# The last unit's left and right sides made for four batches at once in place of two

## The chip, the cores and the metric

The kernel runs on the 8 cores of one Trainium2 chip, which share no work: every core computes 16 of the 128 batches. The metric is device time in microseconds of the slowest core. The engines of a core are named as in the profile: PE (TensorE, matmuls), PEld (its weight loads), DVE (VectorE), ACT (ScalarE), POOL (GpSimd) and SP (SyncE, which issues the DMAs). Each engine runs its own list of instructions strictly in order; semaphores tie the lists together.

## What is computed

For each batch of 128 rows and 384 columns, two layers of graph attention, a residual and a last norm:

```python
def layer(h, l):                                   # l = 0, 1
    m_left  = einsum('bsh,oh->bso', h, W_left[l])
    m_right = einsum('bsh,oh->bso', h, W_right[l])
    u_left  = einsum('bih,bjh->bij', h, m_left) / sqrt(H)
    u_right = einsum('bih,bjh->bij', h, m_right) / sqrt(H)
    u = u_left * adj_tri + u_left * diag_mask + u_right * swapaxes(adj_tri, 1, 2)
    p = exp(u) * adj
    attention = p / (sum(p, axis=2) + 1e-10)
    h_lin = einsum('bsh,oh->bso', h, W_lin[l]) + b_lin[l]
    ctx = matmul(attention, h_lin)
    return relu(layer_norm(ctx, ln_a[l], ln_b[l]))  # std with ddof=1, eps 1e-3
out = layernorm(x + layer(layer(x, 0), 1))
```

## The kernel before, in words

A core's 16 batches are four quads of four batches (QB = 4, so 4 x 128 = 512 columns). A unit is one layer of one quad; the eight units run in the order (layer, quad) = (0,0), (0,1), (0,2), (1,0), (0,3), (1,1), (1,2), (1,3). The last one, LAST, is unit 7; below it is u, and unit 6 is v. A unit's stages overlap with the next unit's: while PE makes u's sides, v's contexts, norms and residuals are still under way.

Every matmul is made in three passes of split operands: a value is a high part (`_hi`, written by ACT as a rounded copy) and a low part (`_lo`, value minus high part, by DVE or POOL). `three_passes` (L441) issues high x high, high x low, low x high (L442 to L444).

The stages of a unit:

- **sides** (PE, L460): the left and right weights times h, one group for each of 2 sides and 3 chunks of 128 columns, into one of four PSUM banks (`ps_r`, a ring). ACT's `sides_high` (L656) and DVE's `sides_low` (L837) split the group into `g_hi` and `g_lo`; the bank is then free. Units 0 to 6 make six groups of 512 columns, all four batches at once. The last unit is cut by `halves` (L76) into batches 0, 1 and batches 2, 3: twelve groups of 256 columns. `group` (L95) tells for group k which half, side and chunk it is; in the last unit the sides alternate, so that chunk c is ready after 2 (c + 1) groups.
- **linear** (PE, L502), four times, one for each batch, into a bank of the same ring; DVE adds the bias (`linear_sum`), ACT and POOL split (`linear_high`, `linear_low`; in the last unit DVE's `linear_low_last` for batches 2 and 3). `RING_ORDER` (L106) and `RING_ORDER_LAST` (L107) give the order in which groups and linears take the banks; `wait_bank` makes PE wait for the split of what was there four places before.
- **scores** (PE, L516): h times the split sides, three chunks, into `ps_u`. In the last unit batch 3 uses batch 0's slot, so its scores wait until the softmax of batches 0 and 1 is split (`p_lo_done`).
- the softmax (`soft_parts`, L79: in the last unit batches 0 and 1 together, then 2, then 3): DVE `select_scores`, `mask_scores`, ACT `exponentials`, DVE `attention`, ACT `attention_high`, DVE `attention_low`.
- **context** (PE, L532): attention times linear, into one of two banks by b % 2. In u, contexts 2 and 3 wait until the banks of 0 and 1 have been read by `normalise(u, 0)` and `normalise(u, 1)`. In v, ACT's `take_context` copies the context to SBUF.
- the layer norm of a layer-1 unit: DVE `layer_stats`, `layer_moments`, POOL `deviation` (a power), DVE `layer_den`, `layer_scale`, `layer_bias`. Some batches (`by_gpsimd`, L87: 0 and 1 of u, 1 to 3 of v) then go ACT `normalise`, POOL `scale_a`, POOL `shift_b`; the others DVE `scale_a`, DVE `affine`. Relu and residual are DVE's `add_residual`, but for batches 0 and 1 of u ACT's `relu_out` and POOL's `add_residual`.
- the last norm: DVE `output_stats`, `output_moments`, POOL `output_rstd`, DVE `output_bias`, ACT `output_norm` or `end_norm` (u's batch 3: DVE `end_norm`), and SP stores; u's batches are stored one by one.

For units 0 to 6 loops set the order; for the last unit each engine's list is written out by hand, for PE from L588, ACT from L772, DVE from L1089 and POOL from L1273. These lists are what sets the order of the work around the change.

Of the kernel before, what the change touches and what calls it, by code (L numbers as in the profile page):

```python
# [26 lines left out]
QB = 4  # L27


def gnn_attention_resnorm_kernel(nc, x_nat, x0_t, x_t, adj_pair, w0_blocks, w1_side, w_lin_t, rows, cols, out):  # L30
# [6 lines left out]
    HC = H // P  # L37
# [38 lines left out]
    def halves(u):  # L76
        return [range(0, 2), range(2, 4)] if u == LAST else [range(QB)]
# [24 lines left out]
    def groups(u):  # L102
# [4 lines left out]
    RING_ORDER_LAST = ([("g", k) for k in range(0, 6)]  # L107
                       + [("l", 0), ("l", 1)]
                       + [("g", k) for k in range(6, 10)]
                       + [("l", 2)]  # L110
                       + [("g", k) for k in range(10, 12)]
                       + [("l", 3)])
# [28 lines left out]
    with ctx:  # L141
# [298 lines left out]
        def _(pe):  # L440
# [162 lines left out]
            sides(u, 6)  # L603
            sides(u, 7)
            context(u, 0)
            sides(u, 8)
            context(u, 1)
            sides(u, 9)
            linear(u, 2)
            sides(u, 10)  # L610
            sides(u, 11)
            scores(u, 2, range(HC - 1))
            scores(u, 3, range(HC - 1))
            scores(u, 2, range(HC - 1, HC))
            scores(u, 3, range(HC - 1, HC))
# [5 lines left out]
        def _(act):  # L621
# [152 lines left out]
            take_context(v, 1)  # L774
            sides_high(u, 0)
            sides_high(u, 1)
            take_context(v, 2)
            sides_high(u, 2)
            take_context(v, 3)
            output_norm(v - 1, [1])  # L780
            sides_high(u, 3)
            output_norm(v - 1, [2])
            sides_high(u, 4)
            output_norm(v - 1, [3])
            sides_high(u, 5)
            normalise(v, 1)
            linear_high(u, 0)
            normalise(v, 2)
            normalise(v, 3)
            exponentials(u, 0)  # L790
            linear_high(u, 1)
            attention_high(u, 0)
            sides_high(u, 6)
            sides_high(u, 7)
            sides_high(u, 8)
            sides_high(u, 9)
            normalise(u, 0)
            normalise(u, 1)
            sides_high(u, 10)
            sides_high(u, 11)  # L800
            linear_high(u, 2)
            relu_out(0)
            exponentials(u, 1)
            exponentials(u, 2)
            relu_out(1)
            attention_high(u, 1)
            attention_high(u, 2)
            linear_high(u, 3)
            output_norm(v, [0])
            output_norm(v, [1])  # L810
            output_norm(v, [2])
            output_norm(v, [3])
# [5 lines left out]
        def _(dve):  # L818
# [270 lines left out]
            u, v = LAST, LAST - 1  # L1089
            layer_stats(v, 0)  # L1090
            layer_stats(v, 1)
            layer_moments(v, 0)
            sides_low(u, 0)
            sides_low(u, 1)
            layer_stats(v, 2)
            layer_den(v, 0)
            scale_a(v, [0])
            layer_scale(v, 0)
            layer_stats(v, 3)
            sides_low(u, 2)  # L1100
            layer_bias(v, 0)
            affine(v, [0])
            layer_moments(v, 1)
            add_residual(v, [0])
            sides_low(u, 3)
            sides_low(u, 4)
            sides_low(u, 5)
            linear_sum(u, 0)
            output_stats(v, 0)
            layer_den(v, 1)  # L1110
            layer_scale(v, 1)
            layer_bias(v, 1)
            select_scores(u, 0)
            mask_scores(u, 0)
            linear_sum(u, 1)
            attention(u, 0)
            add_residual(v, [1])
            attention_low(u, 0)
            sides_low(u, 6)
            output_stats(v, 1)  # L1120
            sides_low(u, 7)
            add_residual(v, [2])
            layer_stats(u, 0)
            output_stats(v, 2)
            layer_moments(u, 0)
            layer_stats(u, 1)
            layer_moments(u, 1)
# [211 lines left out]
```

## Time and profile before

| what | us |
|---|---|
| runs of the kernel (3): median, lowest, highest | 223.57, 223.35, 248.23 |
| the profiled execution, its own time | 223.7 |
| its span, slowest core (first to last instruction) | 221.6 |
| spans of the 8 cores | 219.8 to 221.6 |
| PE busy in the span | 208.8 |
| DVE busy | 159.6 |
| ACT busy | 112.1 |
| POOL busy | 105.8 |

The profile is one execution on its slowest core. Times are microseconds from the first instruction. PE's busy time says that matmuls were in flight, not that they ran at their peak. A timeline row gives the start, the duration, the engine, the line of the kernel, the operation, what it writes and reads with shapes, how many instructions the row merges and, in square brackets, the idle time ahead of it and what ended that. Durations of neighbours overlap a little, as an engine starts the next instruction before the last has fully ended.

### The profile page before, as it was taken

The numbers are of one execution on the slowest core, as the hardware profiler recorded it, in microseconds if no ns is written. First come the engines' busy times: TensorE is split into PE (matmuls) and PEld (weight loads), VectorE is DVE, ScalarE is ACT, GpSimd is POOL, SyncE is SP. The second block draws the span as 40 slices with busy tenths as digits, with TensorE's granted clock in tenths as the row PEclk, the third lists the DMA queues.
The fourth block names the chain that finished last, engine by engine and source line by source line (L and its number), as shares of the span: only waits on it lengthen the run. The fifth ranks groups of instructions, "written<-read, shape, count | busy, mean of one in ns | idle before, by whom it ended". The sixth has DMA issues, their size and how long they took to land.

```text
span 221.6 us, 3323 instructions; the slowest of 8 cores (219.8 to 221.6 us)
## 1 busy us (share of the span) xinstructions
PE 208.8 (94%) x1171; PEld 186.3 (84%) x1171; DVE 159.6 (72%) x357; ACT 112.1 (51%) x208; POOL 105.8 (48%) x117
## 2 busy tenths in 40 slices
PE   7899999999999999999999999999999999999920
PEld 2588998899888998899888997899888998999910
DVE  0657765469643886469689974759679986999994
ACT  2557544540548325540578218780468227762761
POOL 2008447253273713263239691264139754397931
PEclk9999999999999999999999999999999999999995
DMA  5996950200134003340223000900130035120033
GB/s 146 280 308 215 282 169 0 95 4 0 49 77 163 1 4 79 71 133 0 53 67 121 1 0 13 271 2 0 47 78 21 0 82 207 57 88 0 0 142 142
DMA packets 11264, 19.22 MB, mean 87 GB/s; under 512 B 1776, under 2 KB 8816, under 8 KB 11248
## 3 DMA queue, kind: packets, MB, share of 16 engines
q1 hardware_dynamic: 10960, 18.62, 27.7%
q10 hardware_dynamic: 288, 0.39, 0.6%
q8 instruction: 9, 0.15, 0.3%
q14 instruction: 7, 0.06, 0.1%
HBM read 12.72 MB, written 3.15 MB: 72 GB/s over the span
## 4 chain that ended last, share of the span: by engine, by line
PE 77%; DVE 13%; issue 3%; ACT 2%; DMA 2%; POOLq 0%; POOL 0%; DVEq 0%; ACTq 0%
PE ps_r L444 18%; PE ps_r L442 18%; PE ps_r L443 18%; PE ps_u L442 4%; PE ps_u L443 4%; PE ps_u L444 4%; PE ps_c L546 2%; DMA z_t<-w_blocks 2%; PE ps_c L548 2%; PE ps_c L547 2%; DVE stat_o L989 2%; DVE y L981 1%; DVE y L967 1%; DVE lin L853 1%; PE ps_r L487 1%
## 5 line engine op out<-in xcount | busy, mean ns | idle before, releaser
L842 DVE TENSOR_TENSOR g_lo<-ps_r,g_hi 128x512 fp32r<-128x512 f32 (+1 forms) x54 | 33.5, 628 | 33.9 <-ACT g_hi L662 33.8
L444 PE MATMUL ps_r<-h_hi,ws_lo 128*128 128x512 f32 (+1 forms) x156 | 57.2, 367 | 0.0
L442 PE MATMUL ps_r<-h_hi,ws_hi 128*128 128x512 f32 (+1 forms) x156 | 57.1, 366 | 0.0
L443 PE MATMUL ps_r<-h_lo,ws_hi 128*128 128x512 f32 (+1 forms) x156 | 56.9, 365 | 0.0
L1189 POOL TENSOR_TENSOR lin_lo<-lin,lin_hi 128x384 fp32r<-128x384 f32 x30 | 29.1, 982 | 51.6 <-ACT lin_hi L672 51.6
L662 ACT ACTIVATE g_hi<-ps_r 128x512 fp32r<-128x512 f32 (+1 forms) x54 | 29.2, 547 | 28.3 <-PE ps_r L444 25.1
L1184 POOL TENSOR_TENSOR h_lo<-h,h_hi 128x512 fp32r<-128x512 f32 x21 | 29.3, 1406 | 21.0 <-ACT h_hi L631 21.0
L444 PEld LDWEIGHTS ps_r<-h_hi,ws_lo 128*128 128x128 f32 x156 | 29.3, 188 | 5.0
L672 ACT ACTIVATE lin_hi<-lin 128x384 fp32r<-128x384 f32 x31 | 15.5, 523 | 35.7 <-DVE lin L853 35.7
L443 PEld LDWEIGHTS ps_r<-h_lo,ws_hi 128*128 128x128 f32 x156 | 29.3, 188 | 4.2
L442 PEld LDWEIGHTS ps_r<-h_hi,ws_hi 128*128 128x128 f32 x156 | 29.3, 188 | 3.9
L442 PE MATMUL ps_r<-wl_hi,h_hi 128*128 128x384 f32 x96 | 32.3, 337 | 0.0
L444 PE MATMUL ps_r<-wl_hi,h_lo 128*128 128x384 f32 x96 | 32.2, 336 | 0.0
L443 PE MATMUL ps_r<-wl_lo,h_hi 128*128 128x384 f32 x96 | 32.2, 336 | 0.0
L442 PE MATMUL ps_u<-g_hi,h_hi 128*128 128x256 f32 x96 | 26.8, 280 | 0.0
L443 PE MATMUL ps_u<-g_lo,h_hi 128*128 128x256 f32 x96 | 26.6, 277 | 0.0
L444 PE MATMUL ps_u<-g_hi,h_lo 128*128 128x256 f32 x96 | 26.5, 276 | 0.0
L442 PEld LDWEIGHTS ps_u<-g_hi,h_hi 128*128 128x128 f32 x96 | 18.0, 188 | 0.4 <-DVE g_lo L842 0.4
L442 PEld LDWEIGHTS ps_r<-wl_hi,h_hi 128*128 128x128 f32 x96 | 18.0, 188 | 0.4 <-DVE wl_lo L834 0.3
L443 PEld LDWEIGHTS ps_r<-wl_lo,h_hi 128*128 128x128 f32 x96 | 18.0, 188 | 0.1
L444 PEld LDWEIGHTS ps_u<-g_hi,h_lo 128*128 128x128 f32 x96 | 18.0, 188 | 0.0
L443 PEld LDWEIGHTS ps_u<-g_lo,h_hi 128*128 128x128 f32 x96 | 18.0, 188 | 0.0
(103 smaller groups left out, 355.8 us busy)
## 6 DMA issues: line engine op xcount, KB each, us to landing
h<-z_t SPq DMA_DIRECT2D x64, 48.0 KB, 1.9
h<-x_t SPq DMA_DIRECT2D x3, 768.0 KB, 8.3
x_res<-x_nat SPq DMA_DIRECT2D x3, 768.0 KB, 6.9
out<-y SPq DMA_DIRECT2D x2, 768.0 KB, 4.2
y<-w_lin_t SPq DMA_DIRECT2D x2, 576.0 KB, 7.4
masks<-adj_pair SPq DMA_DIRECT2D x4, 256.0 KB, 3.7
adj_nat<-adj_pair SPq DMA_DIRECT2D x4, 256.0 KB, 5.3
h<-x_t SPq DMA_DIRECT2D x3, 256.0 KB, 5.6
```

The costliest lines, as they stand in the source:

```text
L442: pe.matmul(out_ap, a_hi, b_hi, start=first, stop=False)
L443: pe.matmul(out_ap, a_hi, b_lo, start=False, stop=False)
L444: return pe.matmul(out_ap, a_lo, b_hi, start=False, stop=last)
L546: pe.matmul(o, ps[0], lins[0], start=True, stop=False)
L547: pe.matmul(o[:, 0:H], ps[0], lins[1], start=False, stop=False)
L548: pe.matmul(o, ps[1], lins[0], start=False, stop=True).then_inc(ctx_done, 1)
L662: nc.scalar.activation(g_hi[:, m, bs.start:bs.stop, side * S:(side + 1) * S], group_bank(u, k, bs), ACT.Copy).then_inc(g_hi_done, 1)
L672: nc.scalar.activation(lin_hi[u % 2][:, b, 0:H], lin_sum(u, b), ACT.Copy).then_inc(lin_hi_done, 1)
L842: nc.vector.tensor_tensor(g_lo[at], group_bank(u, k, bs), g_hi[at].bitcast(fp32), ALU.subtract).then_inc(g_lo_done, 1)
L989: nc.vector.bn_stats(stat_o[u % 2][:, b, 0:6], y[u % 2][:, b, 0:H]).then_inc(stats_o_done, 1)
L1184: nc.gpsimd.tensor_tensor(split_chunk(h_lo, u, c), h32_chunk(u, c), split_chunk(h_hi, u, c).bitcast(fp32), ALU.subtract).then_inc(h_lo_don ...
L1189: nc.gpsimd.tensor_tensor(lin_lo[u % 2][:, b, :], lin32[:, b, :], lin_hi[u % 2][:, b, 0:H].bitcast(fp32), ALU.subtract).then_inc(lin_lo_do ...
```

## The change

Twelve groups of 256 columns in the last unit become six of 512, as in the other units: `halves` returns one range for every unit, and the ring order of the last unit is that of the others, all six groups and then the four linears. The hand-written lists of the last unit are rewritten to match: PE makes all groups ahead of the first scores; ACT, DVE and POOL split six groups instead of twelve and take the work of v and u around them in another order. Shapes other than those of the sides and their splits stay as they are. Which batches go by which engine stays too. The diff follows: first the helpers and PE's list, which in both kernels begins with sides 0 to 5, v's contexts between them, and linear(u, 0).

```diff
     def halves(u):
-        return [range(0, 2), range(2, 4)] if u == LAST else [range(QB)]
+        return [range(QB)]
...
-    RING_ORDER_LAST = ([("g", k) for k in range(0, 6)]
-                       + [("l", 0), ("l", 1)]
-                       + [("g", k) for k in range(6, 10)]
-                       + [("l", 2)]
-                       + [("g", k) for k in range(10, 12)]
-                       + [("l", 3)])
+    RING_ORDER_LAST = RING_ORDER
...
             scores(u, 0)
             scores(u, 1)
             linear(u, 1)
-            sides(u, 6)
-            sides(u, 7)
+            scores(u, 2)
+            linear(u, 2)
             context(u, 0)
-            sides(u, 8)
+            scores(u, 3)
             context(u, 1)
-            sides(u, 9)
-            linear(u, 2)
-            sides(u, 10)
-            sides(u, 11)
-            scores(u, 2, range(HC - 1))
-            scores(u, 3, range(HC - 1))
-            scores(u, 2, range(HC - 1, HC))
-            scores(u, 3, range(HC - 1, HC))
             linear(u, 3)
             context(u, 2)
             context(u, 3)
```

ACT's list of the last unit:

```diff
     u, v = LAST, LAST - 1
     take_context(v, 0)
-    take_context(v, 1)
+    output_norm(v - 1, [1])
     sides_high(u, 0)
     sides_high(u, 1)
+    take_context(v, 1)
+    sides_high(u, 2)
     take_context(v, 2)
-    sides_high(u, 2)
     take_context(v, 3)
-    output_norm(v - 1, [1])
+    output_norm(v - 1, [2])
     sides_high(u, 3)
-    output_norm(v - 1, [2])
+    normalise(v, 1)
     sides_high(u, 4)
+    sides_high(u, 5)
     output_norm(v - 1, [3])
-    sides_high(u, 5)
-    normalise(v, 1)
-    linear_high(u, 0)
     normalise(v, 2)
     normalise(v, 3)
+    linear_high(u, 0)
     exponentials(u, 0)
+    attention_high(u, 0)
     linear_high(u, 1)
-    attention_high(u, 0)
-    sides_high(u, 6)
-    sides_high(u, 7)
-    sides_high(u, 8)
-    sides_high(u, 9)
+    exponentials(u, 1)
     normalise(u, 0)
-    normalise(u, 1)
-    sides_high(u, 10)
-    sides_high(u, 11)
+    exponentials(u, 2)
     linear_high(u, 2)
-    relu_out(0)
-    exponentials(u, 1)
-    exponentials(u, 2)
-    relu_out(1)
     attention_high(u, 1)
     attention_high(u, 2)
     linear_high(u, 3)
+    normalise(u, 1)
     output_norm(v, [0])
     output_norm(v, [1])
+    relu_out(0)
     output_norm(v, [2])
+    relu_out(1)
     output_norm(v, [3])
     end_norm(0)
     end_norm(1)
```

DVE's list in its new order (the old one stands at L1090 to L1178):

```
sides_low(u, 0), layer_stats(v, 0), sides_low(u, 1), layer_stats(v, 1), layer_moments(v, 0), layer_stats(v, 2)
sides_low(u, 2), layer_den(v, 0), scale_a(v, [0]), layer_stats(v, 3), layer_moments(v, 1), layer_scale(v, 0)
layer_bias(v, 0), layer_den(v, 1), sides_low(u, 3), affine(v, [0]), add_residual(v, [0]), sides_low(u, 4)
layer_scale(v, 1), layer_bias(v, 1), sides_low(u, 5), linear_sum(u, 0), add_residual(v, [1]), output_stats(v, 0)
output_stats(v, 1), select_scores(u, 0), add_residual(v, [2]), mask_scores(u, 0), linear_sum(u, 1), output_stats(v, 2)
attention(u, 0), select_scores(u, 1), mask_scores(u, 1), attention_low(u, 0), add_residual(v, [3]), layer_stats(u, 0)
attention(u, 1), layer_moments(u, 0), linear_sum(u, 2), select_scores(u, 2), layer_den(u, 0), layer_stats(u, 1)
layer_scale(u, 0), layer_bias(u, 0), layer_moments(u, 1), mask_scores(u, 2), output_stats(v, 3), layer_den(u, 1)
attention(u, 2), layer_scale(u, 1), output_moments(v, 0), layer_bias(u, 1), linear_low_last(2), attention_low(u, 1)
linear_low_last(3), attention_low(u, 2), layer_stats(u, 2), layer_moments(u, 2), output_bias(v, 0), scale_a(u, [2])
layer_den(u, 2), layer_stats(u, 3), layer_scale(u, 2), affine(u, [2]), layer_moments(u, 3), add_residual(u, [2])
output_stats(u, 0), scale_a(u, [3]), output_moments(u, 0), output_stats(u, 1), output_moments(u, 1), layer_den(u, 3)
output_bias(u, 0), output_stats(u, 2), layer_scale(u, 3), output_bias(u, 1), output_moments(u, 2), affine(u, [3])
add_residual(u, [3]), output_bias(u, 2), output_stats(u, 3), output_moments(u, 3), end_norm(3)
```

POOL's list:

```diff
     deviation(v, 0)
     deviation(v, 1)
     scale_a(v, 1)
-    linear_low(u, 0)
     shift_b(v, 1)
     scale_a(v, 2)
     shift_b(v, 2)
-    linear_low(u, 1)
     scale_a(v, 3)
     shift_b(v, 3)
+    linear_low(u, 0)
+    linear_low(u, 1)
     deviation(u, 0)
     deviation(u, 1)
     scale_a(u, 0)
+    output_rstd(v, 0)
+    scale_a(u, 1)
+    deviation(u, 2)
     shift_b(u, 0)
-    scale_a(u, 1)
-    output_rstd(v, 0)
     shift_b(u, 1)
     add_residual(0)
     add_residual(1)
+    deviation(u, 3)
     output_rstd(u, 0)
-    deviation(u, 2)
-    deviation(u, 3)
     output_rstd(u, 1)
     output_rstd(u, 2)
     output_rstd(u, 3)
```

## Rows read from the trace of the kernel before

**Rows 1.** Head of the page: span, then each engine's busy us.

```profile
span 221.6 us, 3323 instructions; the slowest of 8 cores (219.8 to 221.6 us)
PE 208.8 (94%) x1171; PEld 186.3 (84%) x1171; DVE 159.6 (72%) x357; ACT 112.1 (51%) x208; POOL 105.8 (48%) x117
```

**Rows 2.** Busy us (count) of PE, PEld, DVE, ACT, POOL by stretch; last unit.

```profile
187.50:192.80 5.30, 5.30 (x41) 5.30 (x41) 5.10 (x21) 4.28 (x10) 1.76 (x3) 1.00 0.00 0
...
198.50:203.70 5.20, 5.14 (x36) 4.81 (x35) 5.10 (x19) 1.83 (x4) 3.94 (x5) 1.00 0.01 3
...
212.00:219.20 7.20, 0.00 (x0) 0.00 (x0) 6.35 (x25) 3.05 (x5) 2.71 (x5) 0.73 0.47 178
```

**Rows 3.** Timeline, PE: start, duration, line, operation; units 6 and 7.

```profile
165.03 0.39 PE L442 MATMUL ps_r<-h_hi,ws_hi 128*128 128x512 f32 x1
...
171.21 0.34 PE L442 MATMUL ps_r<-wl_hi,h_hi 128*128 128x384 f32 x1
...
181.86 0.28 PE L442 MATMUL ps_r<-h_hi,ws_hi 128*128 128x256 f32 x1
...
183.98 0.37 PE L553 MATMUL ps_c<-lin_hi,p_hi 128*128 128x386 f32 x1
...
191.21 0.34 PE L442 MATMUL ps_r<-wl_hi,h_hi 128*128 128x384 f32 x1
...
192.80 0.28 PE L442 MATMUL ps_u<-g_hi,h_hi 128*128 128x256 f32 x1
...
194.86 0.33 PE L442 MATMUL ps_r<-wl_hi,h_hi 128*128 128x384 f32 x1
...
199.12 0.45 PE L560 MATMUL ps_c<-lin_hi,p_lo 128*128 128x386 f32 x1
...
209.87 0.41 PE L553 MATMUL ps_c<-lin_hi,p_hi 128*128 128x386 f32 x1
```

**Rows 4.** Timeline, ACT: a side split of 512 columns; normalise of batch 0.

```profile
171.41 0.60 ACT L662 ACTIVATE g_hi<-ps_r 128x512 fp32r<-128x512 f32 x1
...
203.03 0.68 ACT L730 ACTIVATE y<-ps_c,nb_ln,k_ln 128x384 f32<-128x384 f32 x1 [0.39 <-DVE nb_ln L937]
```

**Rows 5.** Timeline, DVE: splits, statistics, softmax, residuals, end of the last unit.

```profile
164.80 0.69 DVE L842 TENSOR_TENSOR g_lo<-ps_r,g_hi 128x512 fp32r<-128x512 f32 x1
...
186.54 1.02 DVE L903 BATCH_NORM_STATS2 stat<-y 128x6 f32<-128x384 f32 x2 [0.97 <-ACT y L702]
...
187.73 0.75 DVE L842 TENSOR_TENSOR g_lo<-ps_r,g_hi 128x256 fp32r<-128x256 f32 x2
...
197.42 1.31 DVE L981 SCALAR_TENSOR_TENSOR y<-y,x_res 128x384 f32<-128x384 f32 x1
...
198.65 0.41 DVE L891 TENSOR_TENSOR p_lo<-ps_u,p_hi 128x256 fp32r<-128x256 f32 x1
...
200.61 0.55 DVE L903 BATCH_NORM_STATS2 stat<-ps_c 128x6 f32<-128x384 f32 x1
...
202.77 0.16 DVE L937 SCALAR_TENSOR_TENSOR nb_ln<-mv,k_ln 128x1 f32<-128x1 f32 x1
...
213.99 0.61 DVE L967 SCALAR_TENSOR_TENSOR ps_c<-ps_c,k_ln,row_tab 128x384 f32<-128x384 f32 x1
...
214.70 0.56 DVE L981 SCALAR_TENSOR_TENSOR y<-ps_c,h 128x384 f32<-128x384 f32 x1
...
218.67 0.48 DVE L1011 TENSOR_SCALAR y<-y,mv_o,rstd_o 128x384 f32<-128x384 f32 x1 [0.67 <-POOL rstd_o L1206]
```

**Rows 6.** Timeline, POOL: passes of v, then of batches 0 and 1.

```profile
197.29 1.02 POOL L1216 TENSOR_TENSOR y<-y,row_tab 128x384 f32<-128x384 f32 x1
...
203.78 1.01 POOL L1211 TENSOR_TENSOR y<-y,row_tab 128x384 f32<-128x384 f32 x1 [0.71 <-ACT y L730]
...
208.55 2.00 POOL L1223 TENSOR_TENSOR y<-y,h 128x384 f32<-128x384 f32 x2
...
213.45 0.55 POOL L1200 TENSOR_TENSOR sd<-mv,exponents 128x1 f32<-128x1 f32 x1 [0.64 <-DVE mv L909]
```

## What the change will do to the time: the prediction

> **What bounds the kernel now.** I read first the page's head [rows 1], then the table of engines by stretch over the last unit [rows 2], then the timelines of TensorE, ScalarE, VectorE and GpSimd over that unit [rows 3 to 6]. The change touches nothing ahead of unit 7 (u), so the question is only what happens from 181.86 us, where u's first side matmul starts [rows 3], to the end of the last instruction, 218.67 + 0.48 = 219.15 us [rows 5]. The span ends 2.45 us after that (221.6), which is the last store; the execution took 223.7 us, 2.1 us more than its span, and the median of the runs is 223.57. I add the change to 223.7 and subtract 0.1 to stand on the median.
>
> The reader should see three things. TensorE is full until its work ends (5.30 of 5.30 us in the stretch from 187.5), but its last context starts at 209.87 [rows 3] and from 212 it does nothing [rows 2]: the last 7 us belong to VectorE, ScalarE and GpSimd. VectorE is as full (5.10 of 5.30, then 5.10 of 5.20, then 6.35 of 7.20) [rows 2], so its hand-written order is the second limit. And GpSimd, with idle time on average, carries batches 0 and 1 of u after their context: six passes of about 1 us each, from 203.78 to 210.55 [rows 6]. Those passes lie wholly under TensorE's last scores, linear and contexts. That cover is what I watch.
>
> **The change part by part.**
>
> *TensorE's work.* Three groups of 512 columns, 27 matmuls, run from 165.03 to 171.21: 0.229 us each, 2.06 us a group of nine. Two groups of 256, 18 matmuls, run from 181.86 to 183.98: 0.118 us each, 1.06 us a group [rows 3]. Twelve of the old cost 12.7 us, six of the new 12.4: 0.3 us less. No real price here.
>
> *Splitting the sides.* ScalarE's 512-column split is 0.60 us [rows 4]; VectorE's is 0.69 against 0.75 for two of 256 [rows 5]. Six times 0.06 is 0.4 us off VectorE; on ScalarE I bound the saving between nothing and the like amount.
>
> *When the first scores can start.* This is the large term. Before, six groups of 256 stood ahead of them, and the other six came later, in the shade of the softmax: scores(u, 0) starts at 192.80 [rows 3]. Now all six groups of 512 stand ahead. With four contexts of v (three matmuls each at 1.59/9 = 0.177 us, so 0.53) and linear(u, 0) (191.21 to 192.80, 1.59 us) the sum is 181.86 + 6 x 2.06 + 4 x 0.53 + 1.59 = 197.9 us, 5.1 us later.
>
> *The head of the queues.* ScalarE's first instruction is take_context(v, 0), whose matmuls now stand behind two groups of 2.06 us rather than of 1.06 us; they end near 186.7. The side splits stand behind it and behind one output_norm, so ScalarE ends sides_high(u, 0) near 188.4, and VectorE, which asks for that split first, starts there, not at 186.54 [rows 5]. That is 1.9 us of VectorE lost, against 0.4 saved. From there I lay its new list down, up to sides_low(u, 5): six splits at 0.62 (0.69 less the overlap with the next), four layer_stats at 0.5, twelve small instructions at 0.14 (0.16 less the overlap), and scale_a, affine and add_residual of v's batch 0 at 0.53 [rows 5], 9.0 us; two collisions with GpSimd (below), 1.35 us; and a rest of 0.45 us at layer_stats(v, 3), whose context now ends near 192.4. sides_low(u, 5) so ends near 199.2, not at the 197.9 at which its matmuls and ScalarE would allow it. The third chunk of scores(u, 0), due on TensorE at 198.6, waits for it about 0.65 us. Bounds: nothing if VectorE runs unhindered, 1.3 us if one more instruction is held up.
>
> *Contexts 0.* scores 0 and 1 take 2.06 us (192.80 to 194.86) [rows 3], so they end at 197.9 + 2.06 + 0.65 = 200.65. TensorE then has linear(u, 1), scores(u, 2) and linear(u, 2), 1.59 + 1.03 + 1.59 us, and reaches context(u, 0) at 204.9. The low part of the softmax is ready 198.65 + 0.41 = 199.06 before, 4.2 us behind the scores [rows 3, 5]; the same gives 204.9. The list gives more: after 199.2 it has two linear_sum, two of v's residuals and three output_stats at about 0.5, six softmax steps at 0.3 to 0.4 and two collisions, 3.5 + 1.9 + 1.2 us, so 205.8. I take 205.75, as VectorE is full in the rows that these instructions had before [rows 2]; context(u, 0) ends near 206.2 instead of 199.12 + 0.45 = 199.57 [rows 3].
>
> *Batch 0 normalised.* From that end to the end of normalise(u, 0), 203.03 + 0.68 = 203.71 [rows 4], the chain takes 4.14 us, of which 1.0 is VectorE coming late to layer_stats (200.61) [rows 5]. The new list asks for these statistics straight away, but puts linear_sum(u, 2) and select_scores(u, 2) between; 3.4 us gives 209.6 us. This is 5.9 us later than before.
>
> *GpSimd's list.* Behind it come scale_a(0), output_rstd(v), scale_a(1), deviation(u, 2), shift_b(0), shift_b(1), add_residual(0), add_residual(1), deviation(u, 3): six passes at about 1.0 us and three powers at 0.55, somewhat more for the one over four batches [rows 6], 7.8 us, and some 0.5 us in which scale_a(1) waits for normalise(u, 1), which ScalarE makes only after linear_high(u, 3). deviation(u, 3) so ends near 218.0, where it ended at 213.45 + 0.55 = 214.0 [rows 6]. Queued behind it on GpSimd are all four output_rstd, and on VectorE layer_den(u, 3); behind output_stats(u, 0), which waits for add_residual(0) near 216.5, VectorE holds the rest of batch 3. The cover is gone: TensorE ends only near 212.5, and six of the nine instructions come after that.
>
> *The end.* Before, 214.0 to 219.15 is 5.15 us, with affine and residual of batch 2 (0.61 and 0.56) [rows 5] inside; these now lie ahead, as GpSimd is what is late. 5.15 less 1.1, plus 0.5 for the statistics of batches 0 to 2 that move in, is about 4.6 us: end_norm(3) ends at 222.6 us, 3.45 us later. The store behind it is unchanged, and v's stores (done with by ScalarE near 217) are out before. Sum: 223.7 + 3.4 = 227.1; on the median 227.0 us.
>
> *Holding up VectorE by GpSimd.* Nothing in the old trace shows how the new interleaving collides, so I bound it. add_residual(v, 1) takes 1.31 us at 197.42 while shift_b runs from 197.29 to 198.31, and the like with a PSUM input takes 0.56 us at 214.70 [rows 5, 6]: 0.75 us for a collision. I have four in the new list ahead of context(u, 0) (affine(v, 0) and the residuals of v's batches 0, 1 and 2, each asked for while GpSimd is inside a pass of v), 0.5 to 0.8 us each by where in the pass it falls, 2.6 us together; sooner or later in the pass it could be nothing or 1.0. With one fewer, all later times fall by 0.75; with three more on the path, which v's residuals could meet as they alternate with GpSimd's passes, they rise by 2.2 us. The Trainium skill ("SBUF — State Buffer", section "Who interferes with whom") says that a VectorE instruction with two SBUF inputs and a GpSimd instruction that reads SBUF exclude each other for the whole instruction. These two rows agree with it; by it a collision may cost a whole GpSimd pass, and four of them 4.0 us where I have 2.6, which would make the sum 228.4 us.
>
> **The rivals.**
>
> *Fewer, larger instructions win (not slower).* Here the tail is set by the work on TensorE and VectorE alone: 0.3 us less on the one, 0.4 us less on the other, and batch 0's chain again hidden. Time: 223.57 - 0.7 = 222.9 us. For it speaks that both engines are full [rows 2]. Against it: it decides only if normalise(u, 0) ends by about 206, so that GpSimd is through by 214, and TensorE's order alone puts context(u, 0) at 204.2 to 204.9 and normalise at 207.8 at the earliest; even that gives 1.6 us slower. The Trainium skill ("VectorE: DVE Perf Modes", section on the TRN2 errata) holds that VectorE and ScalarE pay a fixed cost for each instruction, so that tiles of 512 or more are better; by its table (120 and 172 cycles from PSUM) I estimate 0.75 and 0.85 us off the two engines for six fewer. The rows give VectorE's part as 0.4 us, so the rule holds here at about half that size; by its figures this rival's time would be 222.5 us. I give the rival 0.08.
>
> *Hidden in part.* VectorE meets one or two collisions fewer, sides_low(u, 5) is not late, and normalise(u, 0) ends near 208; GpSimd's nine instructions then end near 216, and the end is 1.3 to 2.6 us later: 225.5 us. Chance 0.27.
>
> *The forecast.* 226.2 to 228 us, 0.36.
>
> *Collisions and late splits (slower still).* If v's residuals and the layer biases of u each lose a GpSimd pass, context(u, 0) ends past 207.5 and contexts 2 and 3, which wait for normalise(u, 0) and (u, 1), push batch 3 too: 2 us more than the forecast, 229 us; four more collisions at 0.75 give 230. VectorE's 96 per cent in [rows 2] speaks for it; the rest at layer_stats(v, 3), which could take up some of it, against it. Chance 0.29.
>
> **How the numbers follow.** The likeliest is the laid-out sum, 227.0 us. Leaving out the not-slower rival's 0.08 below and about 0.1 of the slower one above 230, the range is 224.6 (the early end of the partly hidden case) to 230.0 (four more collisions); from 226.2 to 228 lies the forecast itself. Two per cent (4.5 us), about what a measurement of this kernel can tell from no change, lies at 228.0: the last rival lies above it, and 0.01 of the forecast, so slower has 0.30; faster needs 219.1 us, to which only the not-slower rival could reach if the old waits went too, 0.02 of its 0.08; the rest, 0.68, is within.
>
> **What would show it.** In the new trace: scores(u, 0) first on TensorE at 197.9 (right if within 1 us); VectorE's first side split at 188.4; a wait of TensorE on VectorE's side split inside scores(u, 0); normalise(u, 0) ending near 209.6; GpSimd busy without a rest from about 210 to 218 and deviation(u, 3) behind both residuals; VectorE waiting for GpSimd's add_residual near 216; end_norm(3) near 222.6. If normalise(u, 0) ends by 207, or deviation(u, 3) does not wait behind the residuals, the prediction is wrong at its large term; if TensorE, not GpSimd and VectorE, is what ends last before 219, it is wrong altogether.

## The result, and the profile after

The changed kernel takes 225.55 us (median of four runs) against 223.50 us for the kernel before on the same chip: a ratio of 1.010, 95% interval 1.0074 to 1.0127. It is slower by 1 per cent. It lies in the range and within 2 per cent, but 1.45 us below the 227.0 us that the prediction held likeliest; 225.5 us was the number of the rival "hidden in part".

The head of the page after; it answers to [rows 1]:

```profile
span 224.8 us, 3203 instructions; the slowest of 8 cores (222.1 to 224.8 us)
PE 208.6 (93%) x1117; PEld 183.9 (82%) x1117; DVE 159.8 (71%) x351; ACT 111.1 (49%) x202; POOL 106.2 (47%) x117
```

This execution took 226.55 us, and its span is 3.2 us longer than the old one, 1.28 us of that ahead of unit 7: v's softmax starts at 183.11 in place of 181.83, in work that the change does not touch. From here on I therefore measure a **stretch**, from the start of ScalarE's exponentials of v to the end of the last end_norm. It is 219.15 - 181.83 = 37.3 us before and 222.56 - 183.11 = 39.45 us after: 2.14 us more. On the eight cores of the execution before it is 37.30 to 37.32, on those after 39.42 to 39.66 (median 39.45), so it tells differences of 0.3 us (two_passes, below, is an exception). Times after are set beside old ones less 1.28 us.

Its ends on ScalarE after, and the end of TensorE's last context in the kernel before:

```profile
183.11 0.58 ACT L668 ACTIVATE ps_u<-ps_u 128x512 f32<-128x512 f32 x1 [3.27 <-DVE ps_u L857]
...
209.44 0.67 ACT L717 ACTIVATE y<-ps_c,nb_ln,k_ln 128x384 f32<-128x384 f32 x1 [2.99 <-DVE nb_ln L918]
```

```profile
211.50 0.34 PE L560 MATMUL ps_c<-lin_hi,p_lo 128*128 128x386 f32 x1
```

TensorE's timeline after, as [rows 3]: the first scores, the third chunk of batch 0's scores, the end of context(u, 0), and contexts 2 and 3:

```profile
199.21 0.28 PE L437 MATMUL ps_u<-g_hi,h_hi 128*128 128x256 f32 x1
...
199.80 0.28 PE L439 MATMUL ps_u<-g_hi,h_lo 128*128 128x256 f32 x1
200.08 0.39 PE L437 MATMUL ps_u<-g_hi,h_hi 128*128 128x256 f32 x1
...
206.45 0.44 PE L555 MATMUL ps_c<-lin_hi,p_lo 128*128 128x386 f32 x1
...
210.97 0.41 PE L548 MATMUL ps_c<-lin_hi,p_hi 128*128 128x386 f32 x1 [0.60 <-ACT p_hi L677]
211.72 0.45 PE L553 MATMUL ps_c<-lin_lo,p_hi 128*128 128x384 f32 x1 [0.34 <-DVE lin_lo L840]
...
212.67 0.36 PE L555 MATMUL ps_c<-lin_hi,p_lo 128*128 128x386 f32 x1
```

VectorE, as [rows 5]: the first split; affine and residual of v's batch 0; the last split; residuals 1 and 2; then behind TensorE's end:

```profile
189.66 0.69 DVE L823 TENSOR_TENSOR g_lo<-ps_r,g_hi 128x512 fp32r<-128x512 f32 x1 [2.82 <-ACT g_hi L649]
...
196.49 0.93 DVE L948 SCALAR_TENSOR_TENSOR y<-y,k_ln,row_tab 128x384 f32<-128x384 f32 x1
197.53 1.03 DVE L962 SCALAR_TENSOR_TENSOR y<-y,x_res 128x384 f32<-128x384 f32 x1
...
199.35 0.68 DVE L823 TENSOR_TENSOR g_lo<-ps_r,g_hi 128x512 fp32r<-128x512 f32 x1
...
200.41 1.27 DVE L962 SCALAR_TENSOR_TENSOR y<-y,x_res 128x384 f32<-128x384 f32 x1
...
202.86 0.94 DVE L962 SCALAR_TENSOR_TENSOR y<-y,x_res 128x384 f32<-128x384 f32 x1
...
213.91 0.94 DVE L904 SCALAR_TENSOR_TENSOR den<-sd,eps_s 128x1 f32<-128x1 f32 x1
...
216.65 0.56 DVE L970 BATCH_NORM_STATS2 stat_o<-y 128x6 f32<-128x384 f32 x1
...
222.08 0.48 DVE L992 TENSOR_SCALAR y<-y,mv_o,rstd_o 128x384 f32<-128x384 f32 x1 [0.67 <-POOL rstd_o L1181]
```

GpSimd, as [rows 6]: from batch 0's first pass to deviation(u, 3):

```profile
210.18 1.00 POOL L1186 TENSOR_TENSOR y<-y,row_tab 128x384 f32<-128x384 f32 x1
211.14 1.41 POOL L1181 TENSOR_TENSOR rstd_o<-mv_o,exponents 128x4 f32<-128x4 f32 x1
212.51 0.86 POOL L1186 TENSOR_TENSOR y<-y,row_tab 128x384 f32<-128x384 f32 x1
213.34 0.54 POOL L1175 TENSOR_TENSOR sd<-mv,exponents 128x1 f32<-128x1 f32 x1
213.85 1.81 POOL L1191 TENSOR_TENSOR y<-y,row_tab 128x384 f32<-128x384 f32 x2
215.62 1.82 POOL L1198 TENSOR_TENSOR y<-y,h 128x384 f32<-128x384 f32 x2
217.39 0.56 POOL L1175 TENSOR_TENSOR sd<-mv,exponents 128x1 f32<-128x1 f32 x1
```

What to see: the first scores come at 197.93 on the old scale (192.80 before). TensorE's third chunk starts 0.28 us behind the matmul ahead of it where 0.12 is the pace, so the wait is 0.16 us. context(u, 0) ends at 206.89 (205.61; 199.57 before), normalise(u, 0) at 210.11 (208.83; 203.71), deviation(u, 3) at 217.95 (216.67; 214.0). But TensorE's last context ends at 213.03, which is 211.75: within 0.1 us of the 211.84 before. Nothing was lost on TensorE in sum. What grew is the tail behind it, from 7.3 to 9.5 us; and in it VectorE is at work for 5.62 of the last 6.50 us:

```profile
206.40:212.40 6.00, 5.07 (x30) 4.29 (x29) 5.86 (x27) 2.60 (x8) 4.52 (x5) 1.00 0.01 3
212.40:216.10 3.70, 0.63 (x3) 0.36 (x2) 3.63 (x12) 2.54 (x5) 3.70 (x6) 0.78 0.12 46
216.10:222.60 6.50, 0.00 (x0) 0.00 (x0) 5.62 (x20) 2.97 (x5) 4.02 (x7) 0.50 0.46 174
```

### The profile page after: what moved, and what is told of

Same layout as the page of the kernel before. It is cut to its first block, busy times and chain, and to the rows that moved or that the text cites. A ratio compares the mean times of both kernels' runs of the same rounds, so it can differ in the third digit from the quotient of the medians.

```text
span 224.8 us, 3203 instructions; the slowest of 8 cores (222.1 to 224.8 us)
## 1 busy us (share of the span) xinstructions
PE 208.6 (93%) x1117; PEld 183.9 (82%) x1117; DVE 159.8 (71%) x351; ACT 111.1 (49%) x202; POOL 106.2 (47%) x117
## 4 chain that ended last, share of the span: by engine, by line
PE 88%; DVE 5%; DMA 3%; issue 1%; ACT 1%; POOLq 0%; POOL 0%; SPq 0%; DVEq 0%; ACTq 0%
PE ps_r L439 21%; PE ps_r L437 21%; PE ps_r L438 21%; PE ps_u L437 5%; PE ps_u L438 5%; PE ps_u L439 5%; DMA h<-x_t 3%; PE ps_c L541 2%; PE ps_c L543 2%; PE ps_c L542 2%; PE ps_r L482 1%; DVE stat L884 1%; DVE stat_o L970 1%; DVE den L904 1%; DVE ps_c L940 1%
## 5 line engine op out<-in xcount | busy, mean ns | idle before, releaser
L823 DVE TENSOR_TENSOR g_lo<-ps_r,g_hi 128x512 fp32r<-128x512 f32 x48 | 32.9, 688 | 37.3 <-ACT g_hi L649 37.1
L439 PE MATMUL ps_r<-h_hi,ws_lo 128*128 128x512 f32 x138 | 54.2, 393 | 0.0
L437 PE MATMUL ps_r<-h_hi,ws_hi 128*128 128x512 f32 x138 | 54.1, 392 | 0.0
L438 PE MATMUL ps_r<-h_lo,ws_hi 128*128 128x512 f32 x138 | 53.9, 391 | 0.0
L649 ACT ACTIVATE g_hi<-ps_r 128x512 fp32r<-128x512 f32 x48 | 28.2, 594 | 26.9 <-PE ps_r L439 23.0
L439 PEld LDWEIGHTS ps_r<-h_hi,ws_lo 128*128 128x128 f32 x138 | 25.9, 188 | 5.7
L438 PEld LDWEIGHTS ps_r<-h_lo,ws_hi 128*128 128x128 f32 x138 | 25.9, 188 | 4.8
L437 PEld LDWEIGHTS ps_r<-h_hi,ws_hi 128*128 128x128 f32 x138 | 25.9, 188 | 4.5
```

Of the source, the lines that this page charges most:

```text
L437: pe.matmul(out_ap, a_hi, b_hi, start=first, stop=False)
L438: pe.matmul(out_ap, a_hi, b_lo, start=False, stop=False)
L439: return pe.matmul(out_ap, a_lo, b_hi, start=False, stop=last)
L649: nc.scalar.activation(g_hi[:, m, bs.start:bs.stop, side * S:(side + 1) * S], group_bank(u, k, bs), ACT.Copy).then_inc(g_hi_done, 1)
L823: nc.vector.tensor_tensor(g_lo[at], group_bank(u, k, bs), g_hi[at].bitcast(fp32), ALU.subtract).then_inc(g_lo_done, 1)
```

## The experiments

My theory: the finish of u's batches 0 and 1 has moved behind TensorE's end. The rivals: VectorE's late start; GpSimd's list alone; VectorE's list alone; collisions; the size of the instructions. Ratios are to the kernel before on the same chip; the stretch is the median over eight cores of one execution. Of the ratios, only those of order256, tail_free and the two built on the kernel before have intervals clear of the changed kernel's; the smaller differences rest on the stretch alone, and for early_scores the two point opposite ways.

| run | ratio, 95% | stretch, us |
|---|---|---|
| before | 1 | 37.31 |
| after | 1.0100 (1.0074 to 1.0127) | 39.45 |
| split_first | 1.0098 (1.0064 to 1.0133) | 39.56 |
| short_shift | 1.0073 (1.0048 to 1.0099) | 39.11 |
| short_stats | 1.0066 (1.0044 to 1.0089) | 39.32 |
| joint | 1.0058 (1.0039 to 1.0077) | 38.47 |
| order256 | 1.0185 (1.0146 to 1.0225) | 41.55 |
| split256 | 1.0126 (1.0098 to 1.0155) | 39.62 |
| two_passes | 1.0076 (1.0048 to 1.0104) | 39.26 |
| tail_free | 1.0032 (1.0005 to 1.0060) | 38.05 |
| before_tail_free | 0.9984 (0.9963 to 1.0005) | 36.89 |
| early_scores | 1.0076 (1.0050 to 1.0102) | 39.74 |
| before_ts | 1.0012 (0.9985 to 1.0039) | 37.36 |
| after_ts | 1.0102 (1.0076 to 1.0128) | 39.83 |

**split_first: is it VectorE's late start?**

```diff
+                if u == LAST - 1:
+                    sides_high(LAST, 0)
                 linear_high(u, 2)
                 linear_high(u, 3)
...
             output_norm(v - 1, [1])
-            sides_high(u, 0)
             sides_high(u, 1)
```

> The changed kernel, in which ScalarE splits u's first group of sides ahead of v's last two linears, so that VectorE need not rest at the head of its list (2.8 us in the changed trace). If the late start of VectorE is what costs the 2.1 us (VectorE full from there to the end), about 1.5 us come back: 0.6 us slower than before the change. If TensorE's order sets the time up to context(u, 0), only its wait of about 0.15 us inside scores(u, 0) and a little of the softmax can come back: 1.7 to 2.1 us slower than before.

Nothing came back (39.56). VectorE's timeline shows why: it splits the first group at once, and then rests for v's contexts and the next split instead.

```profile
189.40 0.68 DVE L824 TENSOR_TENSOR g_lo<-ps_r,g_hi 128x512 fp32r<-128x512 f32 x1
191.40 0.56 DVE L885 BATCH_NORM_STATS2 stat<-y 128x6 f32<-128x384 f32 x1 [1.31 <-ACT y L689]
192.48 0.69 DVE L824 TENSOR_TENSOR g_lo<-ps_r,g_hi 128x512 fp32r<-128x512 f32 x1 [0.52 <-ACT g_hi L649]
...
194.49 0.56 DVE L885 BATCH_NORM_STATS2 stat<-y 128x6 f32<-128x384 f32 x1 [0.58 <-ACT y L689]
...
197.10 0.56 DVE L885 BATCH_NORM_STATS2 stat<-y 128x6 f32<-128x384 f32 x1 [0.86 <-ACT y L689]
```

The 2.8 us of rest at the head were not on the path: TensorE's order sets when v's contexts come.

**short_shift, short_stats and joint: does one list set the end?**

```diff
+                w = 32 if u == LAST else H
-                nc.gpsimd.tensor_tensor(y[n][:, b, 0:H], y[n][:, b, 0:H], b_row, ALU.add).then_inc(pool_affine_done, 1)
+                nc.gpsimd.tensor_tensor(y[n][:, b, 0:w], y[n][:, b, 0:w], b_row[:, 0:w], ALU.add).then_inc(pool_affine_done, 1)
...
+                w = 32 if u == LAST and b < 3 else H
-                nc.vector.bn_stats(stat_o[u % 2][:, b, 0:6], y[u % 2][:, b, 0:H])
+                nc.vector.bn_stats(stat_o[u % 2][:, b, 0:6], y[u % 2][:, b, 0:w])
```

The first edit is short_shift, the second short_stats, and joint is both with ScalarE's relu_out ahead of its output_norm.

> The changed kernel with GpSimd's two shift_b passes of u's batches 0 and 1 cut to 32 of 384 columns (it leaves out the rest of ln_b there). Some 1.5 us less on GpSimd between normalise(u, 0) and deviation(u, 3). If GpSimd's list sets the end, as the prediction has it, the time falls by 1.3 to 1.5 us, to 0.7 us slower than before the change. If VectorE's list sets it after context(u, 0), it falls by 0 to 0.4 us (a collision at layer_den(u, 2) may go): 1.7 to 2.1 us slower than before.

> The changed kernel with the last statistics of u's batches 0, 1 and 2 taken over 32 of 384 columns (it leaves out the rest of the last norm's mean and variance there). About 3 x 0.37 = 1.1 us less on VectorE behind add_residual(u, 2). If VectorE's list sets the end, the time falls by 0.9 to 1.1 us: 1.1 us slower than before the change. If GpSimd's list sets it, VectorE only waits longer for deviation(u, 3): it falls by 0 to 0.4 us, 1.7 to 2.1 us slower.

> The changed kernel with both shortened parts at once (shift_b of u's batches 0 and 1, and the last statistics of batches 0 to 2, over 32 of 384 columns; the rest is left out), and ScalarE's relu_out of batches 0 and 1 ahead of its output_norm of v. Singly they took 0.35 and 0.1 us off the stretch up to the last end_norm, as another engine's list then set it. If the three lists behind context(u, 0) hold each other, so that none alone is the bound, the two together take more than their sum of 0.45: 1.0 to 1.6 us, to 0.6 to 1.1 us over the kernel before. If what sets the end lies elsewhere, they take 0.3 to 0.5 us: 1.6 to 1.8 us over.

Singly 0.34 and 0.13 us of the stretch; together 0.98. In short_shift GpSimd saves 1.36 us on the two passes (0.45 us for both in place of 1.81), and then stands still 0.99 us for ScalarE's relu_out, whose list holds v's output_norm ahead of it:

```profile
216.44 0.45 POOL L1192 TENSOR_TENSOR y<-y,row_tab 128x32 f32<-128x32 f32 x2
217.89 1.82 POOL L1199 TENSOR_TENSOR y<-y,h 128x384 f32<-128x384 f32 x2 [0.99 <-ACT y L708]
```

VectorE gains there too (layer_den(u, 2) takes 0.20 us in place of 0.94), and then waits 0.35 us for this add_residual. In short_stats VectorE saves its 1.1 us, and then stands still for GpSimd's output_rstd:

```profile
220.72 0.16 DVE L987 SCALAR_TENSOR_TENSOR nb_o<-mv_o,rstd_o 128x1 f32<-128x1 f32 x1 [0.36 <-POOL rstd_o L1182]
```

So the prediction's own reading, that GpSimd's list sets the end, does not hold alone, and neither does its opposite. The three lists are ordered against each other so tightly that what one gains another takes. The joint run fell just short of the 1.0 to 1.6 us expected of that, but at twice the sum of the single ones it is on that side. It has three edits, though: ScalarE's new order was run neither alone nor with one of the cuts, so how the 0.98 us divides among them is not shown.

**tail_free and before_tail_free: is it the cover?**

```diff
+    def W(u):
+        return 32 if u == LAST else H
...
-                nc.gpsimd.tensor_tensor(y[n][:, b, 0:H], y[n][:, b, 0:H], a_row, ALU.mult).then_inc(pool_a_done, 1)
+                nc.gpsimd.tensor_tensor(y[n][:, b, 0:W(u)], y[n][:, b, 0:W(u)], a_row[:, 0:W(u)], ALU.mult).then_inc(pool_a_done, 1)
```

The same is done in GpSimd's shift_b and add_residual, ScalarE's relu_out, and VectorE's output_stats of batches 0 and 1.

> The changed kernel with the finish of u's batches 0 and 1 cut to 32 of 384 columns: GpSimd's scale_a, shift_b and add_residual, ScalarE's relu_out and VectorE's last statistics of these two batches (the rest of the columns is left out). TensorE's last context ends at the same place of the unit in both kernels (211.8 us in the old trace, 213.0 less a shift of 1.28 in the new). If the loss is that this finish has moved behind TensorE's end, where nothing covers it, the stretch from v's softmax to the last end_norm falls from 39.45 to 37.0 to 37.6 us and the time to within 0.4 us of the kernel before. If it is batches 2 and 3 or the order of the lists as such, 0.5 to 1.1 us come back at most, as in the joint run.

> The same cut in the kernel before (finish of u's batches 0 and 1 over 32 of 384 columns, the rest left out). If TensorE's last scores, linear and contexts cover this finish there, nothing or little comes back: the stretch stays within 0.4 us of 37.31 us. If the finish counts wherever it stands, 1.5 to 2.2 us come back, as in the changed kernel.

The same cut is worth 1.40 us in the changed kernel and 0.42 in the old. So about 1.0 of the 2.14 us is finish of batches 0 and 1 that was covered and is not any more: shown, but half of what my theory claimed, and both runs missed their numbers a little. The other 1.16 us remain between the two cut kernels (38.05 and 36.89). The tail of the cut one shows where some of it is:

```profile
212.12 0.63 DVE L943 SCALAR_TENSOR_TENSOR ps_c<-ps_c,mv,row_tab 128x384 f32<-128x384 f32 x1
...
212.87 0.55 DVE L887 BATCH_NORM_STATS2 stat<-ps_c 128x6 f32<-128x384 f32 x1
```

```profile
213.81 0.25 POOL L1201 TENSOR_TENSOR y<-y,h 128x32 f32<-128x32 f32 x1 [0.69 <-ACT y L711]
214.47 0.24 POOL L1201 TENSOR_TENSOR y<-y,h 128x32 f32<-128x32 f32 x1 [0.40 <-ACT y L711]
```

TensorE ended its last context at 211.57 + 0.33 = 211.90 there; VectorE reads it (layer_stats(u, 3)) at 212.87, 0.97 us later, behind scale_a of batch 2 and a layer_den that the new list puts first, where it was 0.31 us before (212.15 after 211.84):

```profile
212.15 0.55 DVE L903 BATCH_NORM_STATS2 stat<-ps_c 128x6 f32<-128x384 f32 x1
```

That is 0.66 us later, and GpSimd waits 1.09 us for relu_out behind v's output_norm. No run takes away either of these alone, so what each makes of the 1.16 us is not shown.

**early_scores: does the time of context(u, 0) set it?**

```diff
-            linear(u, 0)
             scores(u, 0)
             scores(u, 1)
+            linear(u, 0)
             linear(u, 1)
             scores(u, 2)
-            linear(u, 2)
             context(u, 0)
             scores(u, 3)
             context(u, 1)
+            linear(u, 2)
             linear(u, 3)
```

On VectorE add_residual(v, 0) moves behind sides_low(u, 5), and the linear_sum behind the scores they now follow.

> The changed kernel, whole, with TensorE's scores of batches 0 and 1 ahead of linear(u, 0), VectorE's last two side splits ahead of v's first residual, and linear(u, 2) behind context(u, 1). By the rows of the changed trace context(u, 0) comes 1.2 to 1.7 us earlier. If the time of context(u, 0) sets how much of the finish of batches 0 and 1 stands behind TensorE's end, a third to a half of that comes back, as 2.14 of 6.06 us were lost: 0.4 to 0.8 us. If the lists behind it hold each other whenever it comes, less than 0.2 us.

context(u, 0) ends 1.0 us earlier on the median, normalise(u, 0) 0.34 us earlier, and the last end_norm 0.29 us later. TensorE's context 2 now waits for linear(u, 2), which was pushed back:

```profile
204.48 0.34 PE L555 MATMUL ps_c<-lin_hi,p_lo 128*128 128x386 f32 x1
...
210.97 0.44 PE L553 MATMUL ps_c<-lin_lo,p_hi 128*128 128x384 f32 x1 [0.81 <-DVE lin_lo L840]
```

The number is that of the second reading of the expectation, but the run does not show that the time of context(u, 0) is worth nothing. Its edit also changed the lists behind that context, and the last context ends 0.29 us later, as the last end_norm does. In the runs that leave the order behind it as it is (after, split_first, split256, order256, two_passes and after_ts) the last end_norm comes 15.64 to 15.70 us behind the end of context(u, 0) on every core, though context(u, 0) ends anywhere from 22.5 to 25.9 us into the stretch. There what context(u, 0) gains or loses arrives at the end in full. In early_scores this distance is 16.97 us, in the kernel before 19.58. So the loss is a context(u, 0) that comes 6.0 us later, less 3.9 us by which the way behind it is shorter.

**two_passes: is it TensorE's order?**

```diff
+                    if u == LAST:
+                        pe.matmul(o, a_hi, b_hi, start=c == 0, stop=False)
+                        last = pe.matmul(o, a_hi, b_lo, start=False, stop=c == HC - 1)
```

> The changed kernel with one of three passes left out of u's sides (low weights times high h, so their last digits are less exact): 18 matmuls of 0.229 us, 4.1 us less on TensorE ahead of the first scores. If the time of the first scores and of context(u, 0) sets the end, these come 3 to 4 us earlier and most of the change's loss comes back: 0.0 to 0.8 us over the kernel before. If the sum of VectorE's work sets it whatever TensorE does, it stays 1.7 to 2.1 us over.

The first scores start 4.1 us earlier, context(u, 0) ends only 0.2 us earlier on the median (22.5 to 24.8 us into the stretch, by core), and 0.2 us come back on the median; by core the stretch is 38.19 to 40.43 us. On the slowest core, core 0, TensorE waits 2.80 us for VectorE's last split inside scores(u, 0), and then works at the lower of its two levels, 1.2 GHz (PEclk 0.50) until 205, when it is back at 2.4. The timeline and then the stretches, with the granted clock behind the busy times:

```profile
201.50 0.46 PE L437 MATMUL ps_u<-g_hi,h_hi 128*128 128x256 f32 x1 [2.80 <-DVE g_lo L827]
...
202.19 0.41 PE L437 MATMUL ps_u<-g_hi,h_hi 128*128 128x256 f32 x1
```

```profile
199.00:200.00 1.00, 0.00 (x0) 0.00 (x0) 1.00 (x2) 0.05 (x1) 0.57 (x1) 1.00 0.00 0
...
203.00:204.00 1.00, 1.00 (x7) 1.00 (x6) 1.00 (x3) 0.00 (x0) 1.00 (x2) 0.50 0.00 0
204.00:205.00 1.00, 1.00 (x5) 1.00 (x5) 0.60 (x3) 0.00 (x0) 0.92 (x2) 0.50 0.00 0
...
206.00:207.00 1.00, 1.00 (x10) 1.00 (x9) 0.67 (x2) 0.06 (x1) 1.00 (x2) 1.00 0.00 0
```

Behind that wait twelve scores matmuls go at 0.21 us each instead of 0.12 and three of the linear at 0.32 instead of 0.18, 1.5 us lost. Core 6 has the same wait, but keeps 2.4 GHz behind it:

```profile
199.39 0.38 PE L437 MATMUL ps_u<-g_hi,h_hi 128*128 128x256 f32 x1 [2.80 <-DVE g_lo L827]
```

```profile
201.00:202.00 1.00, 1.00 (x8) 1.00 (x7) 1.00 (x4) 0.00 (x0) 1.00 (x2) 1.00 0.00 0
```

There context(u, 0) ends at 22.51 us, 1.1 us ahead of core 0's 23.62, and the stretch is 38.19 us. So neither expectation is met cleanly. VectorE's last split was only 1.3 us earlier than in the changed kernel (15.62 against 16.92 us into the stretch), so 1.3 of TensorE's 4.1 us pass on. On core 6 these come back in full. On six cores the lower clock takes all but 0.2 to 0.3 us of them, and on core 1, which has it for twice as long, the stretch is 1.0 us longer than in the changed kernel. Why core 6 kept its clock is not shown.

**order256 and split256: is it the size?** In order256 `halves` gives two ranges again, the two halves of a side follow each other, and all twelve groups stand ahead of the scores. In split256 (second edit; VectorE's like it) only the split of a group is made by two instructions.

```diff
-    RING_ORDER_LAST = RING_ORDER
+    RING_ORDER_LAST = [("g", k) for k in range(2 * NG)] + [("l", b) for b in range(QB)]
...
+        if u == LAST:
+            j, half = divmod(k, 2)
+            return half, j % 2, j // 2
...
+                for part in ([range(0, 2), range(2, 4)] if u == LAST else [bs]):
+                    last = nc.scalar.activation(g_hi[:, m, part.start:part.stop, side * S:(side + 1) * S], group_bank(u, k, part), ACT.Copy)
+                last.then_inc(g_hi_done, 1)
```

> The order of the changed kernel with the sizes of the kernel before: twelve groups of 256 columns, each in a bank of the ring of its own, all of them ahead of the first scores, the two halves of a side one after the other; the first two are split ahead of v's last linears so that the ring does not stop TensorE at its third pair. If the order (scores of batches 0 and 1 five microseconds later) is what costs, it is as slow as the changed kernel or slower, 2 to 3.5 us over before (ring waits and six more instructions on two engines add 0.5 to 1). If the larger instructions themselves cost the time, it is near the kernel before, within 0.7 us.

> The changed kernel with each of u's six sides split by two instructions of 256 columns in place of one of 512, on ScalarE and VectorE: the six instructions on each that the change saves are put back, 0.4 us more work on each engine. If instruction counts matter here, 0.3 to 0.6 us slower than the changed kernel, 2.4 to 2.7 us over the kernel before; if VectorE has slack up to context(u, 0), within 0.2 us of the changed kernel, 2.0 to 2.3 over.

Beside the edits shown, the first two groups are split early and the lists name each half. The small sizes in the new order cost 4.24 us over the old stretch; 1.78 us of it are waits of TensorE for a free bank or a split (1.01, 0.58 and 0.19 us in its timeline), so 2.5 us stay with the order if these waits count in full. That run is confounded by these waits, but it excludes that 512 columns are what costs. split256 puts 0.17 us on the stretch, less than the 0.3 us that can be told; by the time of the whole kernel it is 0.6 us slower than the changed one, with intervals that overlap. So the instruction count is a small term at most.

**before_ts and after_ts: collisions.**

```diff
-                nc.vector.scalar_tensor_tensor(nb_ln[n][:, part], mv[n][:, part, 0], -1.0, k_ln[n][:, part],
-                                               ALU.mult, ALU.mult).then_inc(nb_done, 1)
+                    for b in bs:
+                        one = slice(b, b + 1)
+                        last = nc.vector.tensor_scalar(nb_ln[n][:, one], mv[n][:, b, 0:1], -1.0, k_ln[n][:, one], ALU.mult, ALU.mult)
+                    last.then_inc(nb_done, 1)
```

The same is done for layer_den, both in units 6 and 7 alone; before_ts has it in the kernel before, after_ts in the changed one.

> The kernel before, with layer_den and layer_bias of the last two units written as tensor_scalar, one batch each, with the second operand as a scalar of the partition: one tensor input in place of two. Two layer_bias took 0.96 and 0.91 us in the old trace beside a GpSimd pass in place of 0.16. If the collision comes from the second tensor input and lies on the path, 0.5 to 1.2 us faster than the kernel before; if it is any small instruction that GpSimd holds up, or is off the path, within 0.3 us of it.

> The changed kernel, whole, with layer_den and layer_bias of the last two units as tensor_scalar over one batch each, which the kernel before showed not to be held up by a GpSimd pass (0.33 and 0.21 us where 0.96 and 0.91 stood) and not to gain by it. In the changed trace layer_den(u, 2) takes 0.94 us behind TensorE's end, layer_bias(u, 1) 0.31. If VectorE's list behind TensorE's end is on the path, 0.3 to 0.8 us come back; if GpSimd's passes are, less than 0.2.

The form works: two layer_bias beside a running GpSimd pass take 0.33 us for both and 0.21 us, where 0.96 and 0.91 stood. First the kernel before, then before_ts:

```profile
194.41 0.96 DVE L937 SCALAR_TENSOR_TENSOR nb_ln<-mv,k_ln 128x2 f32<-128x2 f32 x1
...
203.91 0.91 DVE L937 SCALAR_TENSOR_TENSOR nb_ln<-mv,k_ln 128x1 f32<-128x1 f32 x1
```

```profile
198.36 0.33 DVE L946 TENSOR_SCALAR nb_ln<-mv,k_ln 128x1 f32<-128x1 f32 x2
...
207.77 0.21 DVE L946 TENSOR_SCALAR nb_ln<-mv,k_ln 128x1 f32<-128x1 f32 x1
```

```profile
198.12 1.01 POOL L1201 TENSOR_TENSOR lin_lo<-lin,lin_hi 128x384 fp32r<-128x384 f32 x1 [0.43 <-ACT lin_hi L672]
...
207.59 1.03 POOL L1223 TENSOR_TENSOR y<-y,row_tab 128x384 f32<-128x384 f32 x1 [0.82 <-ACT y L730]
```

Yet 1.3 us less on VectorE leave the stretch at 37.36: in the kernel before they were off the path. In the changed kernel the stretch is even 0.38 us longer, with context(u, 0) 0.35 us later. Behind it layer_den(u, 2) takes 0.21 us in place of 0.94, and VectorE then waits 0.66 us for GpSimd's add_residual(0) ahead of output_stats(u, 0). These two runs say that the collisions of small instructions explain none of the 2.14 us. The collisions of the 384-column affine and residuals of v ahead of context(u, 0), 1.9 us of VectorE in the changed trace, were not tested; from sides_low(u, 3) on VectorE rests nowhere there for as much as 0.2 us, so they may count.

## Why the prediction was in range, and where its steps failed

- **First scores at 197.9**: measured 197.93. **VectorE's first split at 188.4**: 188.38. These came straight from rows.
- **sides_low(u, 5) ends at 199.2, TensorE waits 0.65 us**: 198.75 and 0.16 us. The term was mis-sized: four collisions at 2.6 us together were 1.9 (affine 0.93 in place of 0.61, residuals 1.03, 1.27 and 0.94 in place of 0.55). With this context(u, 0) ended at 205.61, not 206.2: 0.59 us of the error.
- **context to normalise, 3.4 us**: 3.22. **GpSimd's list, 8.4 us from there to the end of deviation(u, 3)**: 7.84. The passes ran at 0.9 us in pairs and output_rstd took 1.41, so scale_a(1) did not wait; GpSimd had no rest up to deviation(u, 3), as forecast. 0.18 and 0.56 us of the error.
- **The end, 4.6 us behind deviation(u, 3)**: 4.61. The sum of the three misses, 1.3 us, is the whole distance between 222.6 and 221.28.
- **"That is 1.9 us of VectorE lost"**: true as a rest, wrong as a cost; split_first shows that it was free.
- **VectorE waits for GpSimd's add_residual near 216**: missed, narrowly. output_stats(u, 0) starts at 216.65, within 0.1 us of where VectorE's residual of batch 2 and GpSimd's add_residual(0) both end; after_ts shows the wait, 0.66 us, once VectorE's list is shorter. The step "GpSimd's list" treated one list as the bound where three hold each other; short_shift shows 0.34 us where that step gives 1.4.
- **TensorE ends near 212.5**: 211.75, as before. (The 209.87 that it reads as the start of the last context before is that of context(u, 2); the last one started at 210.77.) The cover did go, but about 1.0 us of the loss is shown to be it. The prediction summed along one chain through the laid-out lists. As far as context(u, 0) that chain is borne out: what moves this context moves the end as much. Behind it the sum came near the end by luck, because VectorE's list arrives with GpSimd's; it did not show which of them could be loosened.
- **The likeliest time, 227.0 us**: missed by 1.45 us. The numbers are nearer to the rival "hidden in part": normalise(u, 0) ends at 208.83 and deviation(u, 3) at 216.67 where that rival has 208 and 216, and the end is 2.14 us later, inside its 1.3 to 2.6.
- **The rival of larger instructions**: by the fixed cost for each instruction that the Trainium skill names ("VectorE: DVE Perf Modes", section on the TRN2 errata), six more splits would have cost VectorE an estimated 0.75 us; split256 shows 0.17 us of the stretch. **Collisions**: the rule for two SBUF inputs ("SBUF — State Buffer", section "Who interferes with whom", of the Trainium skill) also says that an instruction with one such input, outside the two-port modes, is not held up. before_ts agrees, with 0.21 us in place of 0.91; the trace does not show in which mode the instruction ran.

No version here beats the kernel before: the best whole one, before_ts, is at 1.0012 (0.9985 to 1.0039).

## What to carry to other kernels

Cutting the last unit into halves costs twice the instructions, but it lets the first half's finish run under the second half's matmuls; judge such a cut by what is left to do after TensorE's last instruction, here 7.3 against 9.5 us, not by busy time. Where several engines' lists are written against each other, shorten two suspects singly and then together before naming a bound: here 0.34 and 0.13 us, but 0.98 with both and a reordering, which should have been run by itself too. And a shorter instruction or an earlier start is worth nothing until the wait that it removes is shown to end something: here the end kept 15.64 to 15.70 us from context(u, 0) whenever that came, so what counted was what moved this context or shortened the way behind it.

## What was not expected

Around the end of a single wait of 2.80 us in two_passes TensorE's granted clock fell to 1.2 GHz, for 3.4 us on six cores and for 6.8 us on a seventh, while the eighth, with the same wait, stayed at 2.4 GHz. On the six this gave back about 1.1 of the 1.3 us won up to there; in the same place a wait of 0.72 us (early_scores) was followed by 2.4 GHz on all eight. A small VectorE instruction with a per-partition scalar in place of a second tensor passes a running GpSimd pass unhindered (0.21 against 0.91 us).
